# Graph stage: one distance product of 67 stacked rows inside the convolution, routed rows at later taps

## The edit

The three feature rows s stand three times in one product with the weights (w_se and b_se are laid out thrice, at rows 0, 32 and 64 of 67). ScalarE writes s to rows 0 to 2 of both halves of one buffer, s squared to rows 32 to 34 of the first half and to rows 64 to 66 of the second; the rows opposite hold -0.5, all others zero. One product per graph over 67 rows then gives the distances. It runs behind the second tap of the convolution; ScalarE makes h1_hi ahead of these rows. rows_in moves from tap 2 to 8, route_logits from 5 to 11, positions from tap 14 to behind the gate products of z and n. VectorE places the rows after the eviction of the convolution instead of before it. GpSimd sends six pieces, scales the next rows, sends two more, and adds the shift last. One semaphore name, s_zero, is added.

```diff
@@ -51,6 +51,7 @@
 NEG = -1e30
 LN_EPS, RMS_EPS = 1e-5, 1e-6
 DOUBLE = 4
+SQ_A, SQ_B, SK = 32, 64, 67
 
 COLS = ["bn1_g", "bn1_b", "bn1_m", "bn1_v", "bn2_g", "bn2_b", "bn2_m", "bn2_v",
         "bi_r", "bi_z", "bi_n", "bh_r", "bh_z", "bh_n", "ln1", "ln2"]
@@ -481,8 +482,7 @@
             small_raw = own("small_raw", [128, 10 * D])
             small_hi, small_lo = own("small_hi", [128, 10 * D], F32R), own("small_lo", [128, 10 * D], F32R)
             w_msg, b_msg = own("w_msg", [128, D]), own("b_msg", [128, D])
-            w_se, b_se = own("w_se", [128, 3]), own("b_se", [3, 1])
-            half3 = own("half3", [3, W])
+            w_se, b_se = own("w_se", [128, SK]), own("b_se", [SK, 1])
             tmp = own("tmp", [128, 2])
             stats, mv = own("stats", [128, GB, 9]), own("mv", [128, 2, GB])
             rstd = own("rstd", [128, GB])
@@ -492,7 +492,7 @@
             h1 = own("h1", [128, W])
             h1_hi = own("h1_hi", [128, GB, N + 2 * PAD], F32R)
             h1_lo = own("h1_lo", [128, GB, N + 2 * PAD], F32R)
-            s3, s3sq = own("s3", [3, W]), own("s3sq", [3, W])
+            s_pair = own("s_pair", [SK, 2, W])
             ex, am = own("ex", [128, W]), own("am", [128, W])
             msg_pre, msg = own("msg_pre", [128, W]), own("msg", [128, W])
             cv = own("cv", [128, W])
@@ -593,13 +593,23 @@
                 def w(k):
                     return small_hi[:, bass.ts(k, D)], small_lo[:, bass.ts(k, D)]
 
+                def distances(g):
+                    t.wait_ge(sg["s3"], g + 1)
+                    t.wait_ge(sg["s3sq"], rise(g, 1, 2))
+                    if not has(g - 1):
+                        t.wait_ge(sg["prep_vec"], 1)
+                    for b in range(GB):
+                        i = t.matmul(p_dist[:, bass.ts(b, N)], s_pair[:, 0, bass.ts(b, N)], s_pair[:, 1, bass.ts(b, N)],
+                                     start=True, stop=True)
+                    i.then_inc(sg["dist"], 1)
+
                 def step(g, par):
                     t.wait_ge(sg["xc_hi"], g + 1)
                     t.wait_ge(sg["xc_lo"], g + 1)
                     if has(g - 1):
                         t.wait_ge(sg["cv"], g)
                     mm3(t, p_conv[:, :], *w(0), xc_hi[:, :], xc_lo[:, :]).then_inc(sg["conv1"], 1)
-                    t.matmul(p_s[0:3, :], w_se[:, :], xc[:, par, :], start=True, stop=True).then_inc(sg["s_out"], 1)
+                    t.matmul(p_s[0:SK, :], w_se[:, :], xc[:, par, :], start=True, stop=True).then_inc(sg["s_out"], 1)
                     if has(g - 1):
                         t.wait_ge(sg["nmp_lo"], g)
                     t.wait_ge(sg["input"], rise(g, 31, 32))
@@ -614,14 +624,6 @@
                     for b in range(GB):
                         i = t.matmul(p_msg[:, bass.ts(b, N)], xc[:, par, bass.ts(b, N)], w_msg[:, :], start=True, stop=True)
                     i.then_inc(sg["msg_out"], 1)
-                    t.wait_ge(sg["s3"], g + 1)
-                    t.wait_ge(sg["s3sq"], g + 1)
-                    for b in range(GB):
-                        cols = bass.ts(b, N)
-                        t.matmul(p_dist[:, cols], s3[:, cols], s3[:, cols], start=True, stop=False)
-                        t.matmul(p_dist[:, cols], half3[:, cols], s3sq[:, cols], start=False, stop=False)
-                        i = t.matmul(p_dist[:, cols], s3sq[:, cols], half3[:, cols], start=False, stop=True)
-                    i.then_inc(sg["dist"], 1)
                     t.wait_ge(sg["h1_hi"], g + 1)
                     t.wait_ge(sg["h1_lo"], g + 1)
                     if not has(g - 1):
@@ -631,20 +633,22 @@
                                 h1_hi[:, :, k:k + N], h1_lo[:, :, k:k + N], start=k == 0, stop=k == TAPS - 1)
                         if k == TAPS - 1:
                             i.then_inc(sg["conv2"], 1)
-                        if has(g - 2) and k == 2:
+                        if k == 1:
+                            distances(g)
+                        if has(g - 2) and k == 8:
                             rows_in(t, g - 2, par)
-                        if has(g - 2) and k == 5:
+                        if has(g - 2) and k == 11:
                             route_logits(t, g - 2)
-                        if has(g - 2) and k == 14:
-                            positions(t, g - 2, par)
-                            if isinstance(g, int) and g - 2 == EARLY_R:
-                                counts(t, EARLY_R)
                     if has(g - 1):
                         t.wait_ge(sg["tz"], g)
                     if has(g - 1):
                         t.wait_ge(sg["hn"], g)
                     mm3(t, p_z[:, :], *w(8), xc_hi[:, :], xc_lo[:, :], stop=False)
                     mm3(t, p_hn[:, :], *w(9), xc_hi[:, :], xc_lo[:, :]).then_inc(sg["gates_x"], 1)
+                    if has(g - 2):
+                        positions(t, g - 2, par)
+                        if isinstance(g, int) and g - 2 == EARLY_R:
+                            counts(t, EARLY_R)
                     if isinstance(g, int) and g - 2 == EARLY_R:
                         t.wait_ge(sg["plan"], 1)
                     if has(g - 1):
@@ -699,11 +703,15 @@
                     if has(g - 1):
                         a.wait_ge(sg["h1_lo"], g)
                     a.activation(h1[:, :], p_conv[:, :], ACT.Relu, bias=bn1_shift, scale=bn1_scale).then_inc(sg["h1"], 1)
-                    a.wait_ge(sg["s_out"], g + 1)
-                    a.activation(s3[:, :], p_s[0:3, :], ACT.Identity, bias=b_se[:, :]).then_inc(sg["s3"], 1)
-                    a.activation(s3sq[:, :], p_s[0:3, :], ACT.Square, bias=b_se[:, :]).then_inc(sg["s3sq"], 1)
                     a.wait_ge(sg["h1"], g + 1)
                     a.activation(h1_hi[:, :, PAD:PAD + N], four(h1[:, :]), ACT.Copy).then_inc(sg["h1_hi"], 1)
+                    if not has(g - 1):
+                        a.wait_ge(sg["prep_vec"], 1)
+                    a.wait_ge(sg["s_out"], g + 1)
+                    a.activation(s_pair[0:3, :, :], p_s[0:3, :].unsqueeze(1).to_broadcast([3, 2, W]), ACT.Identity,
+                                 bias=b_se[0:3, :]).then_inc(sg["s3"], 1)
+                    a.activation(s_pair[SQ_A:SQ_A + 3, 0, :], p_s[SQ_A:SQ_A + 3, :], ACT.Square, bias=b_se[SQ_A:SQ_A + 3, :]).then_inc(sg["s3sq"], 1)
+                    a.activation(s_pair[SQ_B:SQ_B + 3, 1, :], p_s[SQ_B:SQ_B + 3, :], ACT.Square, bias=b_se[SQ_B:SQ_B + 3, :]).then_inc(sg["s3sq"], 1)
                     if has(g - 1):
                         new(a, g - 1)
                     a.wait_ge(sg["msg_pre"], g + 1)
@@ -803,10 +811,6 @@
                         choose(v, g - 2, par)
                     if isinstance(g, int) and g - 3 == EARLY_R:
                         addresses(v, 9, 0, EARLY, 0.0)
-                    if isinstance(g, int) and g - 2 == EARLY_R:
-                        counted(v, 1, float(W))
-                    if has(g - 2):
-                        place(v, g - 2, par)
                     if not has(g - 2):
                         for e in range(4 * g, 4 * g + 4):
                             weight_rest(e)
@@ -816,6 +820,10 @@
                     v.wait_ge(sg["xcb"], g + 1)
                     v.scalar_tensor_tensor(cv[:, :], p_conv[:, :], bn2_scale, xcb[:, par, :], ALU.mult,
                                            ALU.add).then_inc(sg["cv"], 1)
+                    if isinstance(g, int) and g - 2 == EARLY_R:
+                        counted(v, 1, float(W))
+                    if has(g - 2):
+                        place(v, g - 2, par)
                     if has(g - 1):
                         add_back(v, g - 1)
                     if has(g - 1):
@@ -832,12 +840,15 @@
 
                 v.memset(row[:, :, :, :, D + 1], VACANT)
                 v.memset(seen[:, 0, :], 0.0).then_inc(sg["r_seen"], 1)
+                v.memset(s_pair[:, :, :], 0.0).then_inc(sg["s_zero"], 1)
                 v.memset(reach[:, 0:1], 0.0)
                 v.memset(late[:, 0:1], 0.0)
                 v.memset(taken[:, E:E + 1], 0.0)
                 v.memset(h1_hi[:, :, :].bitcast(F32), 0.0)
                 v.memset(h1_lo[:, :, :].bitcast(F32), 0.0)
-                v.memset(half3[:, :], -0.5).then_inc(sg["prep_vec"], 1)
+                v.wait_ge(sg["s_zero"], 1)
+                v.memset(s_pair[SQ_B:SQ_B + 3, 0, :], -0.5)
+                v.memset(s_pair[SQ_A:SQ_A + 3, 1, :], -0.5).then_inc(sg["prep_vec"], 1)
 
                 v.wait_ge(sg["prep_pool"], 2)
                 v.tensor_tensor(bn1_scale, c["col"]("bn1_g"), tmp[:, 0:1], ALU.mult).then_inc(sg["prep_vec"], 1)
@@ -885,11 +896,13 @@
                     if has(g + 1):
                         front(g + 1)
                     if has(g - 2) and g < NG - 1:
-                        send(p, g - 2, par)
+                        send(p, g - 2, par, 0, 6)
+                    if has(g - 1):
+                        row_scale(p, g - 1)
+                    if has(g - 2) and g < NG - 1:
```

(14 more changed lines are left out.)

## What the kernel has to compute

```python
h = relu(bn(conv1d(xc, conv1_w, 0)))               # xc is x transposed, x is layer-normed
x_conv = relu(bn(conv1d(h, conv2_w, 8)) + xc).T    # 17 taps
s = x @ w_se.T + b_se                              # 3 features
sq = sum(s * s, -1)
dist = sq[:, :, None] + sq[:, None, :] - 2 * einsum('bnd,bmd->bnm', s, s)
A = exp(-dist) * mask
x_nmp = einsum('bnm,bmd->bnd', A, relu(x @ w_msg.T + b_msg))
# then a GRU cell of [x_conv, x_nmp] and x: gates r, z, n
```

## The kernel as it stood

| what | value |
|---|---|
| median of three runs | 1837.08 us |
| profiled execution, and its span | 1828.48 us, 1826.6 us |
| TensorE, VectorE, ScalarE, GpSimd busy, of the span | 85%, 74%, 54%, 48% |
| from 200 to 300 us: TensorE, VectorE, ScalarE, GpSimd busy | 96.96, 68.74, 31.40, 49.81 us |
| granted TensorE clock from 200 to 300 us, DMA share | 0.95 of full, 0.57 |
| the product of attention and adjacency (L795), two groups in a row | at 251.34 and 281.05 us |

### One profiled run, no edit

The page is one execution under the profiler, slowest core; times in us unless marked ns, Lnnn a source line. Parts: engine busy times, 40 slices in busy tenths (PEclk is TensorE's granted clock), DMA queues, the critical chain, the costliest instruction groups (busy, mean ns, idle before and its releaser), DMA issues. The chain is left out here.

```text
span 1826.6 us, 31892 instructions
## 1 busy us (share of the span) xinstructions
PE 1560.0 (85%) x9012; PEld 1288.6 (71%) x9012; DVE 1353.4 (74%) x3672; ACT 979.5 (54%) x2200; POOL 874.2 (48%) x825
## 2 busy tenths in 40 slices
PE   5899999999959991899999995998898459999980
PEld 3677777777747871688888884877787347777760
DVE  3576767676769983888888875798988448777764
ACT  2323232323237870677777773876776336566650
POOL 1135453545333006766666304488787615455560
PEclk9999999999979995899999996998989679999995
DMA  7766464546148872333333211121122146666638
GB/s 211 245 154 152 117 158 110 155 113 160 44 148 266 293 235 57 60 62 61 60 59 59 46 19 33 29 62 53 49 61 56 43 187 212 225 227 226 221 133 276
DMA packets 143960, 234.52 MB, mean 128 GB/s; under 512 B 21142, under 2 KB 78234, under 8 KB 138726
## 3 DMA queue, kind: packets, MB, share of 16 engines
q1 hardware_dynamic: 113878, 198.21, 37.8%
q0 software_dynamic: 29824, 33.87, 7.8%
q10 hardware_dynamic: 144, 1.11, 0.2%
HBM read 126.62 MB, written 91.53 MB: 119 GB/s over the span
## 5 line engine op out<-in xcount | busy, mean ns | idle before, releaser
L2612 POOL DMA_INDIRECT halves<-f_yr,f_xr x156 | 154.0, 987 | 164.3 <-DVE f_yr L2550 126.0
L1458 ACT ACTIVATE a_probs<-a_scores,a_top 128x128 f32<-128x128 f32 x512 | 163.7, 392 | 81.3 <-DVE a_top L1553 79.6
L401 POOL DMA_INDIRECT rows<-g_row,g_slot_i x128 | 129.9, 1015 | 151.4 <-DVE g_slot_i L381 117.1
L1639 POOL DMA_INDIRECT x_sb<-results,slot_at x112 | 174.1, 1554 | 36.6 <-issue 26.3
L1549 DVE SCALAR_TENSOR_TENSOR a_scores<-a_adj,a_w_edge,a_bank 128x128 f32<-128x128 f32 x512 | 143.0, 342 | 33.3 <-PE a_bank L118 33.0
L2289 POOL DMA_INDIRECT rows<-a_row,a_slot_i x128 | 126.0, 984 | 53.4 <-issue 48.3
L1371 PEld LDWEIGHTS a_bank<-a_v_ones,a_probsT 128*128 128x128 f32 x1024 | 124.3, 192 | 0.1
L1371 PE MATMUL a_bank<-a_v_ones,a_probsT 128*128 128x17 f32 x1024 | 123.4, 253 | 0.0
L116 PE MATMUL g_bank<-g_h_hi,g_conv_hi 128*128 128x512 f32 x272 | 120.5, 443 | 0.0
L2539 DVE TENSOR_TENSOR f_work<-f_work,f_bank 128x512 f32<-128x512 f32 x117 | 80.5, 688 | 49.7 <-PE f_bank L118 49.7
L116 PE MATMUL a_bank<-a_k_blocks,a_q_hi 128*128 128x512 f32 x192 | 115.7, 602 | 0.0
(11 more groups left out here) (414 smaller groups left out, 4848.4 us busy)
## 6 DMA issues: line engine op xcount, KB each, us to landing
f_wt<-w_dram SPq DMA_DIRECT2D x39, 1152.0 KB, 7.1
rows<-vacant SPq DMA_DIRECT2D x128, 260.0 KB, 5.6
f_xr<-rows SPq DMA_DIRECT2D x78, 260.0 KB, 3.8
f_wt<-w_dram SPq DMA_DIRECT2D x39, 513.5 KB, 5.0
results<-f_yr SPq DMA_DIRECT2D x39, 256.0 KB, 4.4
w_dram<-g_split SPq DMA_DIRECT2D x32, 288.0 KB, 2.5
a_k_blocks<-a_k_split SPq DMA_DIRECT2D x128, 64.0 KB
a_k_blocks<-a_k_split SPq DMA_DIRECT2D x64, 128.0 KB
```

What stands on the lines that cost most here:

```text
L401: p.indirect_dma_start(rows, bass.IndirectOffsetOnAxis(ap=slot_i[:, par, k, b:b + 1], axis=0), row[:, par, b, k, :], None).then_inc(sent[p ...
L1458: i = a.activation(probs[:, u % 2, bass.ts(h, N)], src[:, bass.ts(h, N)], ACT.Exp, bias=top[:, u % 2, h:h + 1])
L1639: p.indirect_dma_start(x_sb[:, GB * g + b, :], None, io["results0"], bass.IndirectOffsetOnAxis(ap=c["slot_at"][:, at:at + 1], axis=0), com ...
L2612: p.indirect_dma_start(halves, bass.IndirectOffsetOnAxis(ap=tile_row(n, b, D + 1, D + 2).bitcast(U32), axis=0), yr[:, n % YR, b, :], None, ...
```

## A guess before measuring

The prediction took a ring through VectorE and GpSimd, closing at about 28.1 us against 29.7 us a group, to bound the graph stage; 1.3 us in each of 13 steady groups, 17 us in all, gave 1820 us, range 1802 to 1833.

## Measured

New time over old: 0.9891, so faster.

| | before | after |
|---|---|---|
| median | 1836.99 us (1835.64 to 1841.56, 4 runs) | 1817.91 us (1816.26 to 1819.27, 4 runs) |
| ratio | | 0.9891, 95% interval 0.9871 to 0.9912 |
| profiled execution, span | 1828.48, 1826.6 us | 1816.26, 1814.4 us |
| steady interval between groups | 30.15 us | 28.70 us |

The change takes 19.1 us off the medians. The last line is (463.19 - 131.56) / 11 before and (449.23 - 133.53) / 11 after: starts of VectorE's product of attention and adjacency (g_am) in the fourth and the fifteenth of the 16 groups. The eleven steady intervals hold 11 x (30.15 - 28.70) = 16 us. The span of the profiled pair shrinks by only 12.2 us, since the profiled execution of before was faster than any of its timed runs.

What follows compares the result with a forecast made beforehand.

Steps and rivals of the forecast that it cites:

- TensorE's 2.5 us less per group: Graph stage: distance products shrink from 3.4 to 0.9 us a group, so TensorE alone could run a group in about 27 us.
- the ring: Graph stage, chain of waits through VectorE and GpSimd: should close at about 28.1 us a group and set the new pace.
- The terms of the ring: GpSimd's earlier row scale takes 2.0 us out; VectorE's placing behind split and eviction puts 1.9 us in, per group.
- the room the ring had: VectorE's wait for TensorE's positions, taken as spare time: 17.7 us in 12 groups, 1.5 us each.
- The cut from there to 1.3 us: Steady groups: gain lowered from up to 1.6 us to 1.3 us each, for TensorE's half-clock stretches still interfering in some.
- The strongest way to the other side: Update's transposes wait for slots, sends start over 2 us later, ring closes at 30.3 us: near 1845 us; slower, chance 0.07.

## Review

### Why the prediction was right, and which of its terms were off

**The main cause.** The 19.1 us (1836.99 to 1817.91 us) come from the distance products. In the kernel before, TensorE set the pace of the graph stage, 30.15 us from group to group in its steady part (VectorE waited 17.7 us in 12 groups for TensorE's positions), and the distances took 3.4 us of it and its clock besides. With the stacked product inside the convolution, the later taps and ScalarE's order, but the old orders of VectorE and GpSimd, the kernel took 1814.01 us against 1840.56, a ratio of 0.9859 (0.9834 to 0.9883), at 28.14 us a group. With the stacking alone undone in the kernel after, it took 1855.59 us, slower than before, since the clock then falls inside the convolution and VectorE waits for the routing product behind it (27.2 us in 12 groups). The other two parts of the change nearly cancel: placing behind the eviction takes the gain away again (1839.52 us, 30.16 us a group, with GpSimd's old order), and GpSimd's new order gives most of it back (ratio 0.9891, 28.70 us a group). GpSimd's order alone in the kernel before makes no difference that can be told from none (1837.68 us against 1840.24, interval of the ratio 0.9961 to 1.0008).

**The forecast.** It said 1820 us, from TensorE's 2.5 us less per group, capped by a ring: VectorE computes the slots of the rows, GpSimd sends the rows and takes the difference dx, VectorE needs dx for its update and, through it, for the slots of the next group. The gain was to be up to 1.6 us a group, taken as 1.3 us in each of 13 groups. Measured were 1.45 us in each of 11 steady intervals and 1817.91 us in all.

**That the ring takes over from TensorE: right.** The trace after has TensorE waiting 24.0 us in 13 groups for VectorE's slots, a wait that was not there before, and VectorE 27.0 us in 11 for GpSimd's difference. With GpSimd's old order put back in the kernel after, the time returned to 1839.52 us.

**The terms of the ring.** From the slots to the uptake of dx the forecast had 16.6 us in place of 18.65; the trace has 16.60, so about 2.0 us went out of the ring. The split and the eviction were to put 1.9 us into the ring; placing behind them cost 30.16 - 28.14 = 2.02 us a group.

**The term that was read off the wrong groups: the room the ring had.** The forecast took 1.5 us, the mean of VectorE's wait for the positions (17.7 us in 12 groups), off an interval of 29.7 us that had been read from one pair of groups. In that pair the wait was 0.90 us, and over the eleven steady intervals it was 15.0 us in 11:

```profile
258.74 0.22 DVE L375 TENSOR_TENSOR g_at_hot<-g_one_hot,g_bank 128x64 f32<-128x64 f32 x1 [0.90 <-PE g_bank L260]
```

```profile
DVE g_at_hot L375 <- PE g_bank L260: 15.0, 11, 2.7
```

With the pair's own wait the sum is 29.7 - 0.9 - 2.0 + 1.9 = 28.7 us, and with both means 30.15 - 1.36 - 2.0 + 1.9 = 28.69 us; 28.70 is measured, and the forecast had 28.1. The twelfth wait, 2.66 us, lies ahead of the steady part. Two of the eleven intervals make most of the difference between 29.7 and 30.15: they took 31.4 and 32.0 us, with waits of 2.66 and 2.67 us for the positions, and both come right behind a half-clock stretch of about seven microseconds, while the other stretches last about three and a half. In the difference the two errors nearly cancel, since an interval that is longer by a longer wait loses that wait too: the forecast had 1.6 us of gain a group, measured were 1.45. The cut from there to 1.3 us, made for the clock, was an allowance and not worked out. That 1820 us came so near is in part luck.

**The term that was missing: the clock.** The forecast counted the distance products by their time and took TensorE's half-clock stretches as a nuisance that stays. In the kernel before they were an effect of these products. There the granted clock falls to 0.51, the lower of its two levels, for 274 to 280 us, in and behind a block of three-row products. With three-row products put back into the kernel after it falls again right behind them, in every steady group, the mean is 0.94, and the kernel takes 1855.59 us. With as many instructions of 67 rows it is 1.00, and the kernel takes 1831.30 us. TensorE waits alike for VectorE in these two kernels, 12.1 us in 12 groups and 13.2 in 13. The Trainium skill, page TensorE: Matmul & The Clock Gate, Part 1: The HAM clock gate, says that the gate goes by how busy TensorE has been recently. For these falls the trace does not show it: the profile has TensorE busy for 4.00 of the 4.00 us before the fall, and what parts the two kernels is the height of the products. (The kernel with three-row products also has three columns in place of 67 in the one product with w_se, which those runs do not part from it; the fall stands right behind the twelve.)

That some half-clock stretches stay was nevertheless right, for another reason. In the kernel after the clock falls five times between 100 and 470 us, now at TensorE's waits of 2.3 to 2.7 us for VectorE's slots, and its mean is 0.98. With GpSimd's old order put back it falls eight times at waits of 2.6 to 2.8 us, and its mean is 0.96, that of the kernel before, with products of 67 rows only. In the three kernels with 67-row products whose waits are at most 1.4 us it does not fall in that stretch. That the waits cause these falls is argued from where they stand; no run tested it by itself.

**The strongest way to the other side.** It was that the transposes of the update would wait for the slots and the sends start later, at 1845 us. That wait did arise, 24.0 us in 13 groups. It costs what the runs say: moving the placing alone ahead again gave 1811.28 us, a ratio of 0.9824 (0.9802 to 0.9846) where the change has 0.9891 (0.9871 to 0.9912). Not all of the wait comes back, because TensorE then waits 18.2 us in 13 groups for the low half of the convolution's result.

**What stays open.** The steady intervals account for 16 of the 19.1 us. The first three intervals of a run sum to between 98 and 105 us, and the part of the span behind the last g_am takes between 1334.6 and 1346.6 us, both in no order that follows the edits, which moves the totals by some microseconds. How the gain of the stacked product divides between fewer instructions and the clock is known only inside the kernel after: 13.4 us for the one, 24.3 for the other, with an uncertainty of several microseconds each. ScalarE's order, with h1_hi first, and the later taps were not tried by themselves.

### What to carry to other kernels

Ask of each wait whether it lies in a ring, and work a ring out from one group of the trace with the waits of that same group; a mean taken from elsewhere spoils the sum. A wait that an engine has in one place is not simply room for more work in another: 1.85 us of waiting late in TensorE's group did not fully hide 1.8 us put in early, which still cost 0.58 us a group. Where an edit joins a gain to reorderings, run the gain without them: here the stacked product with the old orders measured 0.9859 (28.14 us a group), and the whole change 0.9891 (28.70 us a group). The intervals of these two ratios just overlap, so the runs show no gain from the two reorderings together, and do not prove a loss. When the mean clock is low, look up each fall and what stood before it, as a mean of 0.96 had one source in the kernel before and another with GpSimd's old order put back.

### What the runs showed of the hardware

- Behind a row of back-to-back products with three rows each TensorE lost its clock although the profile shows the engine busy throughout: 4.00 us busy of 4.00, then a granted clock of 0.51 for six microseconds. With such products inside the convolution this happened in every steady group, with as many of 67 rows in none. The clock also fell at waits of 2.3 to 2.8 us, five times in the kernel after and eight times with GpSimd's old order put back. The convolution's matmul of 512 columns takes 0.63 us there and 0.40 us at full clock.
- A product of 67 rows takes the time of one of three: the medians of a matmul are 275 and 270 ns, those of a weight load 192 and 187 ns. The Trainium skill, page TensorE: Matmul & The Clock Gate, section Why this matters for your kernels, states that a single matmul over 32 rows takes as long as one over 128; the trace agrees for 3 and 67. Stacking three products into one along the rows thus left the time of a product on TensorE as it was, with a third of the products. On ScalarE it was not free: the three activations into the stacked buffer take 1.09, 0.68 and 0.68 us where two of 0.66 us did.
- Each indirect send takes GpSimd 0.96 us and 0.30 us of issue. Eight of them are 10 us, one behind the other, in a group of 28 to 30 us.
